# An audio tower on one core: router and expert weights issued on ScalarE's queue at the start and split by VectorE in step 0, value and switch weights loaded behind clip 2's frames

## The chip, the cores and the metric

The kernel runs on one core of one Trainium2 chip. A core has five engines with an instruction stream each: TensorE (PE; its weight loads are shown as PEld), VectorE (DVE), ScalarE (ACT), GpSimd (POOL) and SyncE (SP). They work in the order of their own streams and wait for one another by semaphores. SP issues nearly all transfers in this kernel; a transfer issued by SP or ACT runs in that engine's DMA queue, and its bytes are moved by DMA engines, of which the profile counts 16. The metric is the device time of one execution in microseconds (us), median of several runs. Before the change: 835.58 us, median of 3 runs (834.24 to 835.88).

## What is computed

32 audio clips of 40000 samples go through a small network; every token keeps 192 features, every clip 250 tokens:

```python
h = tok(x)                       # frames of 100 samples, window, DFT, power, mel filters, log, DCT, projection
h = h + attn0(layernorm(h))      # queries: tokens 0..63, keys = values: the others; softmax; output mixed by proj_w
h = h + moe(layernorm(h))        # softmax router over 8 experts (192 x 192), top 2 per token
h = h + attn1(layernorm(h))      # normalised over a whole clip, Wq, Wk, Wv, softmax over 250 tokens
h = h + switch(layernorm(h))     # encode to 64, softmax over 8 routes, top 1: w1, gelu, w2, times its probability
```

The part that matters here is the third line's weights: the router (192 x 8 and a bias) and the eight experts (192 x 1536 side by side, and a bias). All eight experts are computed for every token and mixed by weights that are zero but for two.

## The kernel before, in words

The clips are pipelined. Step j works on stage A (frames, DFT, mel, embedding) of clip j, stage B (first attention) of clip j-1, stage C (router) and X (experts) of clip j-2, N and D (second attention) of the clips behind, E (switch) and O (output) of clips j-5 and j-6. There are 38 steps; the first 8 are written out, a loop runs the middle ones, the last are written out again. Within a step, each engine's instructions stand in an order that is written by hand, and an engine that waits holds all that stands behind it in its own stream.

float32 matmuls are replaced by float16 ones: a weight matrix W is split once, at the start, into a high part, the float16 of scale*W, and a low part, the float16 of scale*W - high. The layout of a split tile is [128, 4, columns]: rows 0 to 127 of W and their low part, then rows 128 to 191 (twice, and with bias rows at 64 and 96), and theirs. So a high part takes four instructions (`high_parts`, L523 to L534: one of 128 partitions, two of 64, one of 97) and a low part two (`low_weights`, L1032 to L1039).

- **Loads.** SP issues the "front" group (identity, DFT, mel, DCT, embedding) and in step 0 and step 1 the frames of clips 0 and 1. In step 1 (L369 to L373) it then waits until GpSimd's memsets are done (`s_ones`) and issues four groups one after the other: "attention", "experts", "values", "switch". A group is a list of transfers. "experts" is four: the router's rows 0 to 127 and its other 97 rows (64 of weights, bias rows and zeros between), the experts' rows 0 to 127 (768 KB) and their other 97 rows (582 KB). The frames of clip 2 stand behind all that, in step 2 (L367).
- **Splits.** `SPLITS` (L345) says which weights are split at the end of which step: router and experts at the end of step 1, the values' and the folded query-key weights at the end of step 2, the switch weights at the end of step 3. ACT makes the high part after a wait for the group's load (L524), DVE the low part after a wait for ACT (`s_high`). PE's first router matmul, in step 2, waits for `s_split` (L887).
- **Folds.** At the end of step 0 PE multiplies wq by wk and the encoder by the switch weights (`fold_attention_and_switch`, from L722) after a wait for the "attention" group; ACT copies the results (L703 to L711).
- **Names in the profile.** Buffer and layer numbers are left out there: `w_f` is w1_f, `w_sb` is w2_sb, `b_f` is b2_f, `y_s` the float16 parts of the normalised activations that the router, the experts and later layers multiply, `y_t` the transposed activations of the first attention.

What sets the order around the change is the streams alone. SP: groups, then clip 2's frames. ACT: at the end of step 1 the high parts, and only then step 2's copies (L550, L558, L564). DVE: at the end of step 1 the low parts, and only then step 2's low part of the activations (L1043, L1044), which PE's router matmuls (L752) wait for.

Of the kernel before, what the change touches and what calls it, by code (L numbers as in the profile page):

```python
# [41 lines left out]
ALU = mybir.AluOpType  # L42
# [19 lines left out]
KB = C - KA  # L62
# [3 lines left out]
KG = BIAS_H + 1  # L66
# [7 lines left out]
EXPERT_SCALE = 64.0  # L74
# [4 lines left out]
VALUE_SCALE = 64.0  # L79
# [9 lines left out]
def tower(nc, x, dft, ident, iota, mel_w, dct_w, embed_w, attn_w, router_w, expert_w, wq, wk, wv,  # L89
# [4 lines left out]
    with ExitStack() as ctx:  # L94
        def sb(name, shape, dt=F32):
            return ctx.enter_context(nc.sbuf_tensor(name, shape, dt))
# [4 lines left out]
        def sem(name):  # L101
            return ctx.enter_context(nc.semaphore(name))
# [15 lines left out]
        router_f = sb("router_f", [128, 2, EXPERTS])  # L118
        router_h = sb("router_h", [128, 4, EXPERTS], F16)
        expert_f = sb("expert_f", [128, 2, EXPERTS * C])  # L120
        expert_h = sb("expert_h", [128, 4, EXPERTS * C], F16)
        w1_f = sb("w1_f", [128, 2, EXPERTS * HID])
        w1_h = sb("w1_h", [128, 4, EXPERTS * HID], F16)
        wv_f = sb("wv_f", [128, 2, C])
        wv_h = sb("wv_h", [128, 4, C], F16)


        qk_f = sb("qk_f", [128, 2, 256])
        qk_h = sb("qk_h", [128, 4, 256], F16)
# [111 lines left out]
        s_load = {g: sem(f"s_load_{g}") for g in ("front", "attention", "experts", "values", "switch")}  # L241
        s_ones = sem("s_ones")
        s_high = sem("s_high")
# [29 lines left out]
            sem(n) for n in ("ve_h3", "ve_y3", "ve_best", "ve_hot", "ve_out"))  # L273
        ve_moments = [sem(f"ve_moments{k}") for k in range(4)]
        ve_own = sem("ve_own")

        po_shift = {k: sem(f"po_shift{k}") for k in (0, 2)}
        po_rdev = [sem(f"po_rdev{k}") for k in range(4)]
# [5 lines left out]
        def run(eng, step):  # L284

            def at(j):  # L290
                def clip(stage):
                    b = j - STAGES[stage]
                    return b if 0 <= b < CLIPS else None
                step(j, j % 2, clip)

            for j in range(FIRST_LOOPED):
                at(j)
            with eng.Fori(FIRST_LOOPED, END_LOOPED - 1, 2) as i:
                for par in range(2):
                    step(i + par, par, lambda stage, par=par: i + (par - STAGES[stage]))  # L300
            for j in range(END_LOOPED, CLIPS + LAST):
                at(j)
# [12 lines left out]
        def old(b, back):  # L315

            return not isinstance(b, int) or b >= back

        def first(j, n):

            return isinstance(j, int) and j == n

        def weights(dst, src, bias=None):

            if bias is None:
                return [(dst[:, :, :], src.rearrange("(t p) n -> p t n", t=2))]
            return [(dst[:, 0, :], src[0:KA, :]), (dst[0:bias, 1, :], src[KA:KA + bias, :])]

        LOADS = {
            "front": [(ident_sb[:, :], ident), (dft_sb[:, :], dft), (mel_sb[0:2 * BINS, 0:MEL], mel_w),  # L330
                      (dct_sb[:, :], dct_w), (embed_in[:, :], embed_w)],
            "attention": [(iota_sb[:, :], iota), (attn_sb[:, 0, :], attn_w[0:128, :]),
                          (attn_sb[0:QUERIES + 1, 1, :], attn_w[128:C + 1, :]),
                          (enc_sb[:, :], enc_w), (switch_in[:, :], switch_w),
                          (wq_sb[:, :, :], wq.rearrange("(t p) n -> p t n", t=2)),
                          (wk_sb[:, :, :], wk.rearrange("(t p) n -> p t n", t=2))],
            "experts": weights(router_f, router_w, KG) + weights(expert_f, expert_w, KG),
# [4 lines left out]
        LOADED = {g: 16 * len(loads) for g, loads in LOADS.items()}  # L342


        SPLITS = {1: [(router_f, router_h, EXPERT_SCALE, True, "experts"),  # L345
                      (expert_f, expert_h, EXPERT_SCALE, True, "experts")],
                  2: [(wv_f, wv_h, VALUE_SCALE, False, "values"), (qk_f, qk_h, 1.0, False, "attention")],
                  3: [(switch_f, switch_h, 1.0, True, "attention"), (w1_f, w1_h, HIDDEN_SCALE, True, "switch")]}
        OUT_WEIGHTS = 3

# [3 lines left out]
        @block.sync  # L354
        def _(sp):
            for dst, src in LOADS["front"]:
                sp.dma_start(dst, src).then_inc(s_load["front"], 16)

            def step(j, par, clip):
                a, e = clip("A"), clip("O")  # L360
                if a is not None:
                    if old(a, 2):

                        sp.wait_ge(pe_frames, a - 1)
                    src = frames[a] if isinstance(a, int) else frames[bass.ds(a, 1)].rearrange(
                        "a p t n -> (a p) t n")
                    sp.dma_start(frame_sb[par][:, :, :], src[:, :, 0:FRAME]).then_inc(s_frames[par], 16)  # L367
                if first(j, 1):

                    sp.wait_ge(s_ones, 1)  # L370
                    for group in ("attention", "experts", "values", "switch"):
                        for dst, src in LOADS[group]:
                            sp.dma_start(dst, src).then_inc(s_load[group], 16)  # L373
                if e is not None:

                    sp.wait_ge(ve_out, e + 1)
                    dst = out_tokens[e] if isinstance(e, int) else out_tokens[bass.ds(e, 1)].rearrange(
                        "a p t c -> (a p) t c")
                    ep = (par + STAGES["O"]) % 2
                    sp.dma_start(dst, out_sb[ep][:, :, :]).then_inc(s_stored[ep], 16)  # L380

            run(sp, step)
            for i in range(2):

                sp.wait_ge(s_stored[i], 16 * (CLIPS // 2))
# [136 lines left out]
        def _(act):  # L522
# [13 lines left out]
            def step(j, par, clip):  # L536
# [147 lines left out]
                if e is not None:  # L684

                    act.wait_ge(ve_best, e + 1)
                    for t in range(2):
                        act.activation(route_exp[:, t, :], best[:, t, :], ACT.Exp, bias=neg_best[:, t:t + 1],
                                       accum_out=route_sum[:, t:t + 1]).then_inc(ac_route_exp, 1)
                if isinstance(j, int) and j in SPLITS:  # L690
                    act.wait_ge(s_folded, 2)
                    for split in SPLITS[j]:
                        high_parts(*split)
# [7 lines left out]
                if first(j, 0):  # L701
# [8 lines left out]
                        last = act.activation(switch_f[p:p + 1, 1, :], bank_e[p:p + 1, 0:EXPERTS], ACT.Copy)  # L710
                    last.then_inc(s_folded, 1)  # L711

            run(act, step)

        @block.tensor
# [315 lines left out]
        def _(dve):  # L1031
            def low_weights(full, parts, scale, bias):  # L1032

                dve.scalar_tensor_tensor(parts[:, 1, :], full[:, 0, :], scale, parts[:, 0, :],
                                         ALU.mult, ALU.subtract)
                low, high = (slice(0, BIAS_L + 1), 3) if bias else (slice(0, 128), 2)
                last = dve.scalar_tensor_tensor(parts[low, 3, :], full[low, 1, :], scale, parts[low, high, :],
                                                ALU.mult, ALU.subtract)
                last.then_inc(s_split, 1)  # L1039

            def low_parts(bank, parts):

                dve.tensor_tensor(parts[:, 2, :], bank[:, 0:TOKENS], parts[:, 0, :], ALU.subtract)  # L1043
                return dve.tensor_tensor(parts[0:KB, 1, :], bank[KB:128, TOKENS:2 * TOKENS],  # L1044
                                         parts[KB:128, 1, :], ALU.subtract)
# [39 lines left out]
            def step(j, par, clip):  # L1085
# [18 lines left out]
                if d is not None:  # L1104

                    dve.wait_ge(ac_xnt, d + 1)
                    low_parts(bank_d, xn_s).then_inc(ve_xnt, 1)
                if c is not None:

                    dve.wait_ge(ac_y1g, c + 1)  # L1110
                    low_parts(bank_c, y1_s[cp]).then_inc(ve_y1s, 1)
# [190 lines left out]
                if x_ is not None:  # L1302
                    combine(x_, xp, 3)

                    dve.wait_ge(ve_combined, 8 * x_ + 8)
                    statistics(2, h2[xp], x_, own)
                    own = own + 2
                if isinstance(j, int) and j in SPLITS:
                    for n_, (full, parts, scale, bias, _) in enumerate(SPLITS[j]):
                        dve.wait_ge(s_high, sum(len(SPLITS[i]) for i in SPLITS if i < j) + n_ + 1)  # L1310
                        low_weights(full, parts, scale, bias)
                if first(j, OUT_WEIGHTS):
                    dve.wait_ge(s_high, 7)
                    dve.scalar_tensor_tensor(w2_l[:, :, :], w2_sb[:, :, :], OUT_SCALE, w2_h[:, :, :],
                                             ALU.mult, ALU.subtract)
                    dve.scalar_tensor_tensor(b2_h[32:KB2, :], b2_f[32:KB2, :], OUT_SCALE, b2_h[32:KB2, :],
                                             ALU.mult, ALU.subtract).then_inc(s_split, 1)
# [4 lines left out]
            def own_before(j):  # L1322
                return before(OWN, j)

            run(dve, step)


# [57 lines left out]
```

## Time and profile before

| | us |
|---|---|
| median of 3 runs | 835.58 (834.24 to 835.88) |
| the profiled execution | 837.11 |
| its span, first to last instruction | 835.3 |
| PE busy | 769.1 (92%) |
| VectorE busy | 705.1 (84%) |
| ScalarE busy | 551.9 (66%) |
| GpSimd busy | 315.8 (38%) |
| mean granted clock of PE | 0.982 |

The span counts from the first to the last instruction that the profile records; 1.8 us of the profiled execution lie around it. Busy shares are averages over the whole span, and this kernel's first 60 us are unlike the rest, so stretches are read apart. A line of the page such as `ACT router_h L525 <- DMA expert_f` reads: the instruction of line 525 that writes router_h waited, and a transfer into expert_f was what ended the wait.

### The profile page before, as it was taken

The numbers are of one execution on the slowest core, as the hardware profiler recorded it, in microseconds if no ns is written. First come the engines' busy times: TensorE is split into PE (matmuls) and PEld (weight loads), VectorE is DVE, ScalarE is ACT, GpSimd is POOL, SyncE is SP. The second block draws the span as 40 slices with busy tenths as digits, with TensorE's granted clock in tenths as the row PEclk, the third lists the DMA queues.
The fourth block names the chain that finished last, engine by engine and source line by source line (L and its number), as shares of the span: only waits on it lengthen the run. The fifth ranks groups of instructions, "written<-read, shape, count | busy, mean of one in ns | idle before, by whom it ended". The sixth has DMA issues, their size and how long they took to land.

```text
span 835.3 us, 20818 instructions
## 1 busy us (share of the span) xinstructions
PE 769.1 (92%) x6420; PEld 681.7 (82%) x6420; DVE 705.1 (84%) x2711; ACT 551.9 (66%) x1316; POOL 315.8 (38%) x663
## 2 busy tenths in 40 slices
PE   5397999999999999999999999999999999999865
PEld 3275888888998888888898888888889888888754
DVE  1278899999999999999999999999999999998641
ACT  4346376766777776676676777676677777656653
POOL 2114344334443444334444434433444444433321
PEclk9999899999999999999999999999999999999995
DMA  3200000000000000000000000000000000000000
GB/s 98 71 6 11 1 1 16 15 17 15 15 7 7 14 14 14 14 14 14 14 12 3 13 14 14 14 14 14 14 14 4 10 14 14 9 10 11 11 14 15
DMA packets 19306, 12.86 MB, mean 15 GB/s; under 512 B 9224, under 2 KB 18816, under 8 KB 19274
## 3 DMA queue, kind: packets, MB, share of 16 engines
q1 hardware_dynamic: 19274, 12.47, 5.7%
q8 instruction: 16, 0.26, 0.1%
q14 instruction: 16, 0.13, 0.1%
HBM read 6.32 MB, written 6.14 MB: 15 GB/s over the span
## 4 chain that ended last, share of the span: by engine, by line
PE 46%; DVE 36%; issue 10%; DMA 3%; ACT 3%; DVEq 1%; POOL 1%; SPq 1%; ACTq 0%; POOLq 0%
PE bank_x L752 13%; PE bank_c L759 8%; DVE h L1076 4%; DVE h L1081 3%; DMA expert_f<-in_expert_w 3%; DVE y_s L1044 2%; DVE stats L1050 2%; DVE y L1063 2%; PE bank_b L985 2%; DVE neg_max L1205 2%; PE bank_d L759 2%; DVE qk_tl L1164 2%; PE bank_e L955 2%; DVE h L1295 2%; PE bank_d L993 2%
## 5 line engine op out<-in xcount | busy, mean ns | idle before, releaser
L752 PE MATMUL bank_x<-expert_h,y_s 128*125 128x384 f16 x1024 | 214.3, 332 | 4.2 <-DVE h L1081 4.2
L414 POOL TENSOR_SCALAR var_eps<-moments 125x2 f32<-125x2 f32 x128 | 30.3, 237 | 370.4 <-DVE moments L1057 254.2
L752 PEld LDWEIGHTS bank_x<-expert_h,y_s 128*125 128x125 f16 x1024 | 133.8, 138 | 31.1 <-DVE h L1081 10.1
L1076 DVE SCALAR_TENSOR_TENSOR h<-bank_x,mix_w,h 125x192 f32<-125x192 f32 x256 | 94.2, 408 | 3.0 <-PE bank_x L752 1.4
L418 POOL TENSOR_TENSOR rdev<-var_eps,minus_half 125x2 f32<-125x2 f32 x128 | 91.1, 712 | 10.7
L1081 DVE SCALAR_TENSOR_TENSOR h<-bank_x,mix_w,h 125x192 f32<-125x192 f32 x256 | 93.8, 408 | 0.0
L1050 DVE BATCH_NORM_STATS2 stats<-h 125x6 f32<-125x192 f32 x256 | 79.4, 352 | 6.5 <-ACT h L625 2.1
L752 PE MATMUL bank_x<-expert_h,y_g 97*125 97x384 f16 x256 | 84.9, 332 | 0.0
L759 PE MATMUL bank_c<-y_s,w_h 128*128 128x250 f16 x512 | 74.0, 273 | 4.8 <-ACT units_h L660 3.4
L759 PEld LDWEIGHTS bank_c<-y_s,w_h 128*128 128x128 f16 x512 | 50.3, 103 | 13.5 <-ACT units_h L660 4.3
L625 ACT ACTIVATE h<-bank_a 125x384 f32<-125x384 f32 x32 | 15.7, 490 | 63.4 <-PE bank_a L939 63.4
L1063 DVE TENSOR_SCALAR y<-h,moments,rdev 125x192 f32<-125x192 f32 x128 | 49.9, 430 | 4.1 <-POOL rdev L418 3.1
L843 PE MATMUL bank_e<-w_h,units_h 128*125 128x192 f16 x256 | 48.8, 250 | 1.2 <-ACT units_h L678 1.2
L844 PE MATMUL bank_e<-w_l,units_h 128*125 128x192 f16 x256 | 48.5, 249 | 0.0
L1057 DVE BATCH_NORM_AGGREGATE moments<-stats 125x2 f32<-125x6 f32 x256 | 31.7, 165 | 16.7
L485 POOL TENSOR_TENSOR units_l<-units,units_h 128x500 f16<-128x500 f32 x32 | 36.4, 1136 | 22.4 <-ACT units_h L660 22.4
L678 ACT ACTIVATE units<-bank_c 128x500 f32<-128x500 f32 x32 | 18.8, 587 | 37.5 <-PE bank_c L759 37.5
L489 POOL TENSOR_TENSOR units_l<-units,units_h 128x500 f16<-128x500 f32 x32 | 38.8, 1211 | 11.5 <-ACT units_h L678 11.5
L683 ACT ACT_TABLE_LOAD x33 | 42.3, 1283 | 0.6
L759 PE MATMUL bank_d<-xn_s,qk_h 128*128 128x250 f16 x320 | 39.9, 271 | 2.8 <-DVE xn_s L1044 2.8
L634 ACT ACTIVATE probs_d<-bank_d,neg_max 125x250 f32<-125x250 f32 x64 | 29.4, 464 | 19.2 <-DVE neg_max L1205 19.2
L652 ACT ACT_TABLE_LOAD x32 | 41.1, 1283 | 0.6
(220 smaller groups left out, 2280.9 us busy)
## 6 DMA issues: line engine op xcount, KB each, us to landing
out<-out_sb SPq DMA_DIRECT2D x32, 187.5 KB
frame_sb<-in_x SPq DMA_DIRECT2D x32, 97.7 KB
expert_f<-in_expert_w SPq DMA_DIRECT2D x1, 768.0 KB
expert_f<-in_expert_w SPq DMA_DIRECT2D x1, 582.0 KB
w_sb<-in_w SPq DMA_DIRECT2D x1, 384.0 KB
w_f<-in_w SPq DMA_DIRECT2D x1, 256.0 KB
w_f<-in_w SPq DMA_DIRECT2D x1, 210.0 KB
wv_f<-in_wv SPq DMA_DIRECT2D x1, 192.0 KB, 28.2
```

The source lines that it names most:

```text
L418: pool.tensor_tensor(rdev[k][:, :], var_eps[k][:, :], minus_half[0:T, :], ALU.pow).then_inc(po_rdev[k], 1)
L489: pool.tensor_tensor(units_l[:, 2:4, :], units[:, 2:4, :], units_h[:, 2:4, :], ALU.subtract).then_inc(po_units, 1)
L652: act.preload_act_table(ACT.Gelu)
L683: act.preload_act_table_set("natural_log_exp_and_others")
L752: last = pe.matmul(out_ap, a_, w_, start=(n == 0), stop=(n == len(five) - 1))
L759: last = pe.matmul(out_ap, w_, a_, start=(n == 0), stop=(n == len(five) - 1))
L843: pe.matmul(out_ap, units_h[:, u, half(t)], w2_h[:, u, :], start=(u == 0), stop=False)
L844: pe.matmul(out_ap, units_h[:, u, half(t)], w2_l[:, u, :], start=False, stop=False)
L1050: dve.bn_stats(stats[k][:, t, :], src[:, t, :]).then_inc(ve_own, 1)
L1063: last = dve.tensor_scalar(dst[:, t, 0:C], src[:, t, :], moments[k][:, t, 0:1], rdev[k][:, t:t + 1], ALU.subtract, ALU.mult)
L1076: dve.scalar_tensor_tensor(h2[xp][:, t, :], bank_x[t][0:T, 0:C], mix_w[xp][:, t, 2 * pair:2 * pair + 1], so_far[:, t, :], ALU.mult, ALU.ad ...
L1081: dve.scalar_tensor_tensor(h2[xp][:, t, :], bank_x[t][0:T, C:2 * C], mix_w[xp][:, t, 2 * pair + 1:2 * pair + 2], h2[xp][:, t, :], ALU.mult ...
```

## The change

Three things are altered. The four transfers of the group "experts" are taken out of SP's list of step 1 and issued by ACT, as the first things in its stream, ahead of step 0. SP's step 1 now issues only "attention"; "values" and "switch" are issued in step 2, behind the frames of clip 2. And the split of router and experts leaves `SPLITS` (and with it ACT): DVE makes both parts itself at the end of step 0, the high part with four `tensor_scalar` instructions for each of the two matrices (`high_weights`), the low part as before. A semaphore `ve_high` orders high before low. The count that the last split waits for falls from 7 to 5, as two splits fewer pass through ACT.

```diff
--- before.py
+++ after.py
@@ -273,6 +273,7 @@
             sem(n) for n in ("ve_h3", "ve_y3", "ve_best", "ve_hot", "ve_out"))
         ve_moments = [sem(f"ve_moments{k}") for k in range(4)]
         ve_own = sem("ve_own")
+        ve_high = sem("ve_high")
 
         po_shift = {k: sem(f"po_shift{k}") for k in (0, 2)}
         po_rdev = [sem(f"po_rdev{k}") for k in range(4)]
@@ -342,9 +343,7 @@
         LOADED = {g: 16 * len(loads) for g, loads in LOADS.items()}
 
 
-        SPLITS = {1: [(router_f, router_h, EXPERT_SCALE, True, "experts"),
-                      (expert_f, expert_h, EXPERT_SCALE, True, "experts")],
-                  2: [(wv_f, wv_h, VALUE_SCALE, False, "values"), (qk_f, qk_h, 1.0, False, "attention")],
+        SPLITS = {2: [(wv_f, wv_h, VALUE_SCALE, False, "values"), (qk_f, qk_h, 1.0, False, "attention")],
                   3: [(switch_f, switch_h, 1.0, True, "attention"), (w1_f, w1_h, HIDDEN_SCALE, True, "switch")]}
         OUT_WEIGHTS = 3
 
@@ -368,7 +367,10 @@
                 if first(j, 1):
 
                     sp.wait_ge(s_ones, 1)
-                    for group in ("attention", "experts", "values", "switch"):
+                    for dst, src in LOADS["attention"]:
+                        sp.dma_start(dst, src).then_inc(s_load["attention"], 16)
+                if first(j, 2):
+                    for group in ("values", "switch"):
                         for dst, src in LOADS[group]:
                             sp.dma_start(dst, src).then_inc(s_load[group], 16)
                 if e is not None:
@@ -710,6 +712,8 @@
                         last = act.activation(switch_f[p:p + 1, 1, :], bank_e[p:p + 1, 0:EXPERTS], ACT.Copy)
                     last.then_inc(s_folded, 1)
 
+            for dst, src in LOADS["experts"]:
+                act.dma_start(dst, src).then_inc(s_load["experts"], 16)
             run(act, step)
 
         @block.tensor
@@ -1037,6 +1041,13 @@
                 last = dve.scalar_tensor_tensor(parts[low, 3, :], full[low, 1, :], scale, parts[low, high, :],
                                                 ALU.mult, ALU.subtract)
                 last.then_inc(s_split, 1)
+
+            def high_weights(full, parts, scale):
+
+                dve.tensor_scalar(parts[:, 0, :], full[:, 0, :], scale, None, ALU.mult)
+                for p in (0, KB):
+                    dve.tensor_scalar(parts[p:p + KB, 2, :], full[0:KB, 1, :], scale, None, ALU.mult)
+                return dve.tensor_scalar(parts[0:KG, 3, :], full[0:KG, 1, :], scale, None, ALU.mult)
 
             def low_parts(bank, parts):
 
@@ -1305,12 +1316,20 @@
                     dve.wait_ge(ve_combined, 8 * x_ + 8)
                     statistics(2, h2[xp], x_, own)
                     own = own + 2
+                if first(j, 0):
+
+                    dve.wait_ge(s_load["experts"], LOADED["experts"])
+                    for full, parts in ((router_f, router_h), (expert_f, expert_h)):
+                        high_weights(full, parts, EXPERT_SCALE).then_inc(ve_high, 1)
+                    for n_, (full, parts) in enumerate(((router_f, router_h), (expert_f, expert_h))):
+                        dve.wait_ge(ve_high, n_ + 1)
+                        low_weights(full, parts, EXPERT_SCALE, True)
                 if isinstance(j, int) and j in SPLITS:
                     for n_, (full, parts, scale, bias, _) in enumerate(SPLITS[j]):
                         dve.wait_ge(s_high, sum(len(SPLITS[i]) for i in SPLITS if i < j) + n_ + 1)
                         low_weights(full, parts, scale, bias)
                 if first(j, OUT_WEIGHTS):
-                    dve.wait_ge(s_high, 7)
+                    dve.wait_ge(s_high, 5)
                     dve.scalar_tensor_tensor(w2_l[:, :, :], w2_sb[:, :, :], OUT_SCALE, w2_h[:, :, :],
                                              ALU.mult, ALU.subtract)
                     dve.scalar_tensor_tensor(b2_h[32:KB2, :], b2_f[32:KB2, :], OUT_SCALE, b2_h[32:KB2, :],
```

DVE's stream around the end of step 0, before. `log_s` is the low part of clip 1's log-mel values, the first thing that DVE does in step 1:

```order
L1050 BN_STATS stats<-h_0 125x6 [waits ac_h0]
L1050 BN_STATS stats<-h_0 125x6
L1057 BN_AGGR moments<-stats 125x2 [waits ve_own]
L1057 BN_AGGR moments<-stats 125x2
L1140 TENSOR_TENSOR log_s<-log_mel,log_s 40x250 [waits ac_log]
L1233 RECIPROCAL rsum_b<-bank_b 128x1 [waits pe_mix_b]
```

And DVE's stream there now, from the last instruction of clip 0's statistics on:

```order
L1068 BN_AGGR moments<-stats 125x2
L1047 TENSOR_SCALAR router_h<-router_f 128x8 [waits s_load_experts]
L1049 TENSOR_SCALAR router_h<-router_f 64x8 x2
L1050 TENSOR_SCALAR router_h<-router_f 97x8
L1047 TENSOR_SCALAR expert_h<-expert_f 128x1536
L1049 TENSOR_SCALAR expert_h<-expert_f 64x1536 x2
L1050 TENSOR_SCALAR expert_h<-expert_f 97x1536
L1038 SCALAR_TENSOR_TENSOR router_h<-router_f,router_h 128x8 [waits ve_high]
L1041 SCALAR_TENSOR_TENSOR router_h<-router_f,router_h 65x8
L1038 SCALAR_TENSOR_TENSOR expert_h<-expert_f,expert_h 128x1536 [waits ve_high]
L1041 SCALAR_TENSOR_TENSOR expert_h<-expert_f,expert_h 65x1536
L1151 TENSOR_TENSOR log_s<-log_mel,log_s 40x250 [waits ac_log]
```

Twelve instructions and a wait for the experts' load now stand between clip 0's statistics and all that DVE does in step 1; at the end of step 1 the four low-part instructions are gone.

SP's stream from the last two transfers of "attention" on, before:

```order
L373 DMA wq_sb<-in_wq 96x2x192
L373 DMA wk_sb<-in_wk 96x2x192
L373 DMA router_f<-in_router_w 128x8
L373 DMA router_f<-in_router_w 97x8
L373 DMA expert_f<-in_expert_w 128x1536
L373 DMA expert_f<-in_expert_w 97x1536
L373 DMA wv_f<-in_wv 128x2x192
L373 DMA w_f<-in_w 128x512
L373 DMA w_f<-in_w 105x512
L373 DMA w_sb<-in_w 128x4x192
L373 DMA b_f<-in_b 40x192
L367 DMA frame_sb<-in_x 125x2x100 [waits pe_frames] x5
```

And now:

```order
L371 DMA wq_sb<-in_wq 96x2x192
L371 DMA wk_sb<-in_wk 96x2x192
L366 DMA frame_sb<-in_x 125x2x100 [waits pe_frames]
L375 DMA wv_f<-in_wv 128x2x192
L375 DMA w_f<-in_w 128x512
L375 DMA w_f<-in_w 105x512
L375 DMA w_sb<-in_w 128x4x192
L375 DMA b_f<-in_b 40x192
L366 DMA frame_sb<-in_x 125x2x100 [waits pe_frames] x4
```

The frames of clip 2 are the first of the five frame transfers that stood last before; nine transfers stood ahead of them behind wk, and now none. ACT's stream, not shown, begins with the four transfers of "experts" ahead of its first table load, and loses the eight high-part instructions between step 1's last (L671) and step 2's first (L550).

## Rows read from the trace of the kernel before

**Rows 1.** Busy time by stretch: length, each engine's busy us, granted clock, DMA share, GB/s.

```profile
20.00:40.00 20.00, 8.07 (x27) 5.72 (x25) 4.84 (x17) 6.82 (x16) 3.21 (x7) 1.00 0.25 74
200.00:400.00 200.00, 196.58 (x1711) 177.44 (x1709) 185.62 (x724) 142.94 (x345) 81.24 (x167) 1.00 0.05 13
```

**Rows 2.** The chain that ended last, from its start: start us, us, what.

```profile
9.03 28.04 DMA expert_f<-in_expert_w
...
42.15 1.49 ACT expert_h L531
43.67 1.62 DVE expert_h L1034
45.35 1.75 DVE expert_h L1037
...
48.00 1.20 PE bank_c L752 x10
```

**Rows 3.** Transfers that SP issued, from the timeline: start us, us, instruction.

```profile
0.73 0.42 SPq L357 DMA_DIRECT2D ident_sb<-in_ident  x1
2.75 0.80 SPq L367 DMA_DIRECT2D frame_sb<-in_x  x2
8.27 1.05 SPq L373 DMA_DIRECT2D expert_f<-in_expert_w  x2
9.37 7.25 SPq L373 DMA_DIRECT2D wv_f<-in_wv  x1
```

**Rows 4.** Moved bytes by stretch, columns as in rows 1.

```profile
10.75:11.25 0.50, 0.04 (x1) 0.07 (x2) 0.32 (x1) 0.00 (x0) 0.00 (x0) 1.00 0.80 307
28.00:30.00 2.00, 0.12 (x1) 0.00 (x0) 1.22 (x5) 0.15 (x1) 1.47 (x5) 1.00 0.06 25
```

**Rows 5.** Steps 0 and 1 on the timeline, idle time and its releaser in brackets.

```profile
4.46 1.28 ACT L544 ACT_TABLE_LOAD   x1 [4.46 <-POOL neg_top L407]
11.72 1.19 PEld L728 LDWEIGHTS bank_b<-wk_sb,wq_sb 96*128 96x128 f32 x4
13.37 0.25 DVE L1057 BATCH_NORM_AGGREGATE moments<-stats 125x2 f32<-125x6 f32 x2
25.05 0.41 DVE L1140 TENSOR_TENSOR log_s<-log_mel,log_s 40x250 f16<-40x250 f32 x1 [11.43 <-ACT log_s L589]
30.93 1.30 DVE L1063 TENSOR_SCALAR y<-h,moments,rdev 125x192 f32<-125x192 f32 x2 [1.42 <-POOL rdev L418]
```

**Rows 6.** The start of step 2 on the timeline.

```profile
41.26 0.66 PE L815 MATMUL bank_a<-ident_sb,frame_sb 125*100 125x125 f32 x2 [13.13 <-DMA frame_sb<-in_x]
42.33 0.44 PEld L768 LDWEIGHTS bank_c<-ident_sb,y 125*128 125x128 f32 x2
42.95 0.62 PE L770 MATMUL bank_c<-ident_sb,y 125*128 125x125 f32 x2
44.27 0.58 ACT L564 ACTIVATE y_s<-bank_c 128x500 f16<-128x500 f32 x1
44.86 0.38 ACT L565 ACTIVATE y_g<-bank_c 64x250 f16<-64x250 f32 x1
47.02 0.41 DVE L1043 TENSOR_TENSOR y_s<-bank_c,y_s 128x250 f16<-128x250 f32 x1
```

**Rows 7.** DVE's groups by form: xcount | busy us, mean ns of one | idle before.

```profile
L1063 DVE TENSOR_SCALAR y<-h,moments,rdev 125x192 f32<-125x192 f32 x128 | 49.9, 430 | 4.1 <-POOL rdev L418 3.1
...
L1173 DVE TENSOR_SCALAR denom<-denom 125x2 f32<-125x2 f32 x32 | 5.4, 169 | 1.1
...
L1093 DVE MEMSET y_g<- 1x250 f16 x3 | 0.8, 267 | 4.7 <-POOL neg_top L407 4.5
```

**Rows 8.** PE around step 4's start, one stretch: the columns of rows 1.

```profile
87.00:90.00 3.00, 3.00 (x12) 2.28 (x11) 2.55 (x15) 1.55 (x6) 0.00 (x0) 0.50 0.01 3
```

**Rows 9.** The same four expert matmuls there and 8 us later, from the timeline.

```profile
86.44 1.52 PE L752 MATMUL bank_x<-expert_h,y_s 128*125 128x384 f16 x4
...
94.23 0.81 PE L752 MATMUL bank_x<-expert_h,y_s 128*125 128x384 f16 x4
```

## The prediction

> **What bounds the kernel now.** I read the stretches first. Between 200 and 400 us PE is busy 196.58 of 200 us, so the middle has nothing to gain and the change does not touch it; from 20 to 40 us PE is busy 8.07 of 20 and DVE 4.84 [rows 1]. The change can only move the time at which the pipeline is full. So I read the chain of waits from its start: one transfer, the second part of expert_f (97 rows, 582 KB), holds it for 28.04 us from 9.03 to 37.07; then ACT's high parts (end 43.64), DVE's low parts (43.67 to 47.10), the low part of the activations, and PE's router matmuls at 48.00 [rows 2]. A second wait lies beside it: PE stood 13.13 us until 41.26 for clip 2's frames [rows 6], which were queued behind all weights.
>
> Why the transfer is slow can be read from the bytes. The first part of expert_f, 128 rows and larger, moves at 307 GB/s with 0.80 of the 16 DMA engines busy; from 28 to 30 us, with nothing else moving, the rate is 25 GB/s and the share 0.06, which is one engine of 16 [rows 4]. 582 KB (596 thousand bytes) at 25 GB/s is 24 us. So it is a serial transfer on one DMA engine, and its issue time is not what makes it long.
>
> I count everything to one event that both programs have: the start of DVE's low part of step 2's activations (y_s, L1043), at 47.02 before [rows 6]. From there on both programs do the same work in the same order, and a shift of this event is taken to last to the end.
>
> **When the expert weights land now.** ACT does nothing before 4.46 [rows 5], so four issues cost it nothing. SP's first issue starts at 0.73 and its issues take 0.4 to 0.5 us each [rows 3]; the fourth on ACT starts near 2.3 (estimate). With the 28.04 us of rows 2 it lands at 30.4: the early end, if nothing competes. The late end adds what else must pass the same DMA engine. Before, that was mostly done earlier or came later: from the issue of the first frames at 2.75 to that of the experts at 8.27 (5.5 us for front loads, frames of clips 0 and 1 and "attention") [rows 3], and from 37.07 to 41.26 (4.2 us, the other weights and clip 2's frames) [rows 2, 6]. All of it in between gives 40.1. I take 35.9: the first 5.5 us are queued within 8 us of the start and must share, the rest is issued behind and mostly waits. That is 1.2 us earlier than before, for an issue 6.7 us earlier.
>
> No run here shows two queues at once. The Trainium skill ("DMA: Bandwidth & Descriptors", section on issuing engines not being separate DMA queues) says that transfers started by different engines run on the same 16 DMA engines and interleave, so that a second issuing engine saves only issue time. By that rule the landing is the one that I take; without it, 30.4 and a sum 5.5 us lower.
>
> **DVE's pass.** DVE reaches its new wait at about 13.6, after clip 0's statistics [rows 5], and stands there for some 22 us. This is the added wait. Behind it on DVE stands log_s of clip 1 (25.05 before), which PE's embedding matmuls need, and so all of step 1 to its normalised output. After landing DVE does:
> - Router, high: 4 instructions of 8 columns; the nearest row is 0.17 for a tiny tensor_scalar [rows 7], overlapped 0.15 each: 0.6.
> - Experts, high: 4 of 1536 columns. Not in this trace. Upper bound: the low part of the same columns, 1.75 [rows 2]. Lower bound: a memset of 250 columns takes 0.267 [rows 7]; with 0.06 taken off and put back as fixed, 1.33. The tensor_scalar on 192 float32 columns takes 0.430 [rows 7], which points up. I take 1.5: 6.0 (5.3 to 7.0).
> - Router low 0.3, experts low 43.67 to 47.10 = 3.4 [rows 2], two semaphore waits 0.2 (estimates but for the 3.4).
>
> Sum 10.5. The page "VectorE: DVE Perf Modes" of the Trainium skill (tier table) gives a float32 tensor_scalar from SBUF twice the base rate; the 0.430 us for 192 columns here does not show it. By the page the four would be 0.9 each (estimate) and the sum 2.4 us lower.
>
> ACT loses its high parts, which ran from the landing at 37.07 to 43.64 [rows 2]; the same work now lies behind the landing on DVE, about as dear (6.6 us either way). That trade is worth nothing.
>
> **From there to y_s.** Step 1's rest ran from log_s at 25.05 to the end of y at 32.23 [rows 5]: 7.2 us, a ping-pong of PE, ACT, DVE and GpSimd that does not shorten. Before, it lay in the shadow of the expert load. Now it comes after it: that is the core of my forecast. Then step 2's transposes of y (42.33 to 43.57 [rows 6]) and ACT's two copies (44.27 to 45.24, with 0.1 for each hand-over): 2.4 us. Clip 2's frames no longer hold PE, but PE would only wait for y instead.
>
> y_s starts at landing + 10.5 + 7.2 + 2.4 = landing + 20.1; at 35.9 that is 56.0, against 47.02: **9.0 us later**. The break-even landing is 26.9. Against the profiled execution's 837.11 the sum is 846.1; that execution lies 1.5 above the shown median, so against 835.58 it is **844.6 us**. At the ends: landing 30.4 with 5.3 for the high part gives 49.8, +2.8; 40.1 with 7.0 gives 61.2, +14.2.
>
> The other edits cost nothing: values and switch weights are needed first by ACT's split at the end of step 2, long after they land even if the shared engine delays them by 10 us; if they came after 58 us, they would hold the end of step 2.
>
> **A term that I leave at zero.** From 87 to 90 us the granted clock was 0.50, the lower of its two levels [rows 8], and four expert matmuls took 1.52 us there against 0.81 later [rows 9]. PE work on the chain in that low stretch is about 7.2 us, so it cost some 3.5. Moved starts may lose or repeat this: up to 3.5 us either way.
>
> **Rivals.**
> 1. *The tail lands early* (other side). On a queue of its own the 97-row part is not held to one engine. For: the first part moved at 307 GB/s [rows 4]. Against: the 0.06 share belongs to that shape of transfer, which is unchanged. Landing at 22 gives y_s at 42.1, 4.9 us sooner, 830.7. It decides from a landing of 26.9 on. Chance 0.10.
> 2. *Little competition.* Landing at 30.4, the low bound for the high parts, and the low clock of rows 8 not repeated: +2.8 - 3.5, 834.9, within the noise. For: SP's transfers are small beside the 24 us. Against: they pass the same engine first. Chance 0.09.
> 3. *Starvation.* Rows of 6 KB on ACT's queue alternate with SP's rows of 0.4 to 0.8 KB, and "attention" lands late. PE's fold started at 11.72 and log_s 13.3 us later [rows 5], so attention decides from 46.4 - 13.3 = 33.1 on. Landing at 40: log_s at 53.3 and 6.9 us more than my sum, 851.5. For: attention stands behind frames of many small rows. Against: it is issued within 8 us. Chance 0.17.
>
> That the change does not do what it says has no room: the order shows the moves.
>
> **How the numbers follow.** Forecast 0.64, rivals 0.10, 0.09, 0.17. About 0.2% (1.7 us) is what a measurement can tell from no change. Faster 0.10 (rival 1), same 0.09 (rival 2), slower 0.81 (forecast and rival 3). My own bounds give +2.8 to +14.2, 838.4 to 849.8. The range takes in rival 2's clock and half of rival 3's spread: 836.0 to 853.5; rival 1 and the far end of rival 3 are left out.
>
> **What the profile would show.** Right: a DVE wait at L1047 for expert_f of over 15 us, ended between 30 and 40; the 25 GB/s stretch lasting as long as before; log_s of clip 1 directly behind the split, near 46; PE idle before the embedding matmuls of step 1, not before the frames of clip 2. The expert tensor_scalar rows give 0.9 or 1.5 to 1.75. Wrong: a landing below 27; DVE's wait short; or a PE start of step 0 well after 5.7, which would mean that ACT's rows hold up SP's.

## The result, and the profile after

The change made the kernel slower: 904.9 us, median of 4 runs (903.86 to 905.76), against 835.48 for the kernel before in the same session. The ratio is 1.0833, 95% interval 1.0814 to 1.0852, so 69.6 us (the ratio less 1, times 835.6). The forecast was 844.6 us, in a range from 836.0 to 853.5.

| | before | after |
|---|---|---|
| median, us | 835.48 | 904.9 |
| span of the profiled execution | 835.3 | 904.0 |
| PE busy | 769.1 (92%) | 800.5 (89%) |
| VectorE busy | 705.1 (84%) | 710.9 (79%) |
| ScalarE busy | 551.9 (66%) | 544.3 (60%) |
| mean granted clock of PE | 0.982 | 0.931 |
| y_s of step 2 starts | 47.02 | 55.09 |

VectorE did 6 us more work and PE the same work in 31 us more. Two lines of the page differ in kind. First the kernel before (granted clock in 40 slices, then the queue that brings instructions: packets, MB, share):

```profile
PEclk9999899999999999999999999999999999999995
q14 instruction: 16, 0.13, 0.1%
```

And the kernel after:

```profile
PEclk9979899999898997989899897989999897999996
q14 instruction: 71, 0.58, 0.2%
```

The clock dips again and again all through the middle, where the change edits nothing, and 55 more packets of instructions were fetched during the run.

**The start.** VectorE's timeline of the kernel after, in steps 0 to 2 (start us, us, instruction, idle before and its releaser):

```profile
32.17 0.70 DVE L1047 TENSOR_SCALAR router_h<-router_f 128x8 f16<-128x8 f32 x1 [3.21 <-DMA expert_f<-in_expert_w]
...
33.21 0.95 DVE L1047 TENSOR_SCALAR expert_h<-expert_f 128x1536 f16<-128x1536 f32 x1
34.08 1.91 DVE L1049 TENSOR_SCALAR expert_h<-expert_f 64x1536 f16<-64x1536 f32 x2
36.01 0.96 DVE L1050 TENSOR_SCALAR expert_h<-expert_f 97x1536 f16<-97x1536 f32 x1
...
38.70 1.75 DVE L1041 SCALAR_TENSOR_TENSOR expert_h<-expert_f,expert_h 65x1536 f16<-65x1536 f32 x1
45.62 0.41 DVE L1151 TENSOR_TENSOR log_s<-log_mel,log_s 40x250 f16<-40x250 f32 x1 [5.17 <-ACT log_s L591]
55.09 0.42 DVE L1054 TENSOR_TENSOR y_s<-bank_c,y_s 128x250 f16<-128x250 f32 x1 [2.27 <-ACT y_g L567]
```

The experts had landed by 32.17; the split ended 8.3 us later, at 40.45. But log_s of clip 1 did not follow it: VectorE stood another 5.17 us. What it waited for is seen on PE, in the rows that waited for transfers:

```profile
7.68 0.86 PE L723 MATMUL bank_b<-embed_in,dct_sb 14*41 14x192 f32 x2 [7.68 <-DMA embed_in<-in_embed_w]
21.08 0.66 PE L819 MATMUL bank_a<-ident_sb,frame_sb 125*100 125x125 f32 x2 [12.54 <-DMA frame_sb<-in_x]
33.86 1.62 PE L732 MATMUL bank_b<-wk_sb,wq_sb 96*128 96x192 f32 x4 [6.44 <-DMA wk_sb<-in_wk]
```

The front loads came at 7.68, the first frames at 21.08, and "attention" at 33.86 (before: the fold's weight loads started at 11.72 [rows 5]). On SP one issue explains the last:

```profile
4.81 13.60 SPq L371 DMA_DIRECT2D attn_sb<-in_attn_w  x2
...
22.70 4.06 SPq L371 DMA_DIRECT2D wk_sb<-in_wk  x1
```

The first of these in the kernel before:

```profile
4.80 0.88 SPq L373 DMA_DIRECT2D attn_sb<-in_attn_w  x2
```

Before, the issue of wk started before that of the experts at 8.27 [rows 3]; now SP stood 13.60 us in the issue of two small transfers (145 KB together) that took 0.88. The only thing new beside it was ScalarE's expert transfers: they held up SP's queue, and q1 below tests this by itself. So step 1 is late by two parallel waits, VectorE's split and "attention", and the second ended last.

**The middle.** VectorE's timeline at the start of one pass of the loop in the kernel after:

```profile
230.00 0.25 DVE L1068 BATCH_NORM_AGGREGATE moments<-stats 125x2 f32<-125x6 f32 x2
233.29 0.42 DVE L1054 TENSOR_TENSOR xn_s<-bank_d,xn_s 128x250 f16<-128x250 f32 x1 [3.04 <-issue]
235.54 0.42 DVE L1055 TENSOR_TENSOR xn_s<-bank_d,xn_s 64x250 f16<-64x250 f32 x1 [1.84 <-issue]
236.00 0.42 DVE L1054 TENSOR_TENSOR y_s<-bank_c,y_s 128x250 f16<-128x250 f32 x1
```

"issue" means that no wait shown in the profile explains the gap. It comes ahead of the first two vector instructions of a loop pass, about 52 us apart. VectorE's waits from 200 to 700 us (total, times, longest), first before, where these instructions hardly wait:

```profile
DVE xn_s L1043 <- issue: 2.6, 11, 0.3
```

then after:

```profile
DVE xn_s L1054 <- issue: 25.6, 9, 3.0
DVE xn_s L1055 <- issue: 17.0, 9, 2.1
```

Nine passes in 500 us, with 2.8 and 1.9 us each. From 55 us on, the two lines hold 52.1 us over 11 passes. PE waits for xn_s (from 55 us on, its matmuls into bank_d stood 38.5 us for it; before, 2.8), and its granted clock falls behind the gap. In the pass shown PE stood still from 232.64 to 236.02; from 237 to 243 us the clock was 0.50, the lower of its two levels, and then 1.00 again. Two stretches of this pass and a longer one (kernel after, columns as in rows 1):

```profile
230.00:235.00 5.00, 2.64 (x24) 2.18 (x21) 0.67 (x3) 1.67 (x5) 1.71 (x6) 1.00 0.01 3
235.00:240.00 5.00, 3.98 (x25) 3.52 (x26) 4.05 (x13) 0.68 (x1) 1.16 (x2) 0.62 0.03 7
...
200.00:400.00 200.00, 185.94 (x1522) 166.90 (x1520) 166.63 (x641) 126.38 (x307) 75.25 (x154) 0.92 0.05 13
```

The last row answers to the second of rows 1: PE was busy 196.58 of those 200 us at clock 1.00, now 185.94 at 0.92. The chain that ended last goes through both gaps of a pass:

```profile
230.19 3.00 issue
233.70 1.84 issue
```

### The profile page after: what moved, and what is told of

Same layout as the page of the kernel before. It is cut to its first block, busy times and chain, and to the rows that moved or that the text cites. A ratio compares the mean times of both kernels' runs of the same rounds, so it can differ in the third digit from the quotient of the medians.

```text
span 904.0 us, 20817 instructions
## 1 busy us (share of the span) xinstructions
PE 800.5 (89%) x6420; PEld 707.3 (78%) x6420; DVE 710.9 (79%) x2719; ACT 544.3 (60%) x1308; POOL 314.7 (35%) x663
## 4 chain that ended last, share of the span: by engine, by line
PE 54%; DVE 26%; issue 13%; SPq 2%; ACT 2%; DMA 1%; POOL 1%; DVEq 1%; ACTq 0%; POOLq 0%
PE bank_x L756 16%; PE bank_c L763 8%; PE bank_d L763 4%; DVE h L1087 3%; DVE h L1092 3%; DVE stats L1061 2%; PE bank_c L756 2%; PE bank_b L989 2%; SPq L371 2%; DVE y L1074 2%; PE bank_d L921 2%; DVE h L1306 2%; PE bank_d L997 1%; PE bank_e L959 1%; PE bank_b L865 1%
## 5 line engine op out<-in xcount | busy, mean ns | idle before, releaser
L756 PE MATMUL bank_x<-expert_h,y_s 128*125 128x384 f16 x1024 | 226.4, 346 | 3.2 <-DVE h L1092 3.2
L756 PEld LDWEIGHTS bank_x<-expert_h,y_s 128*125 128x125 f16 x1024 | 141.6, 145 | 32.2 <-DVE h L1092 7.3
L756 PE MATMUL bank_x<-expert_h,y_g 97*125 97x384 f16 x256 | 88.2, 345 | 0.0
L763 PE MATMUL bank_d<-xn_s,qk_h 128*128 128x250 f16 x320 | 50.6, 317 | 38.5 <-DVE xn_s L1055 38.5
L763 PEld LDWEIGHTS bank_d<-xn_s,qk_h 128*128 128x128 f16 x320 | 34.5, 112 | 52.6 <-DVE xn_s L1055 42.7
L597 ACT ACTIVATE qk_th<-bank_d,clip_rvar 128x500 f16<-128x500 f32 x32 | 21.7, 677 | 66.2 <-PE bank_d L763 66.2
L448 POOL COPY h<-h 125x384 f32<-125x384 f32 x32 | 18.7, 584 | 90.1 <-DVE out_sb L1144 84.3
L756 PEld LDWEIGHTS bank_x<-expert_h,y_g 97*125 97x125 f16 x256 | 36.9, 144 | 8.4
```

The costliest lines, as they stand in the source:

```text
L756: last = pe.matmul(out_ap, a_, w_, start=(n == 0), stop=(n == len(five) - 1))
L763: last = pe.matmul(out_ap, w_, a_, start=(n == 0), stop=(n == len(five) - 1))
```

## The experiments

All of them do the whole computation. Two theories stood for the gaps. F: they are instruction fetch. VectorE's code ahead of the loop is 8 instructions longer after the change, so the loop lies elsewhere in the instruction memory. S: they come from the later start, which left the steps in another rhythm.

The Trainium skill ("Runtime: NRT & Kernel Launch", section "Instruction fetch mechanics") states that an engine other than PE holds two blocks of 256 instructions, and that a taken branch out of these two stalls for a fetch. VectorE's loop has 264 instructions in the built program, 8 more than a block, so nearly everywhere it touches two blocks, and at 7 of 256 places (an estimate from the block size that the Trainium skill gives) three. Where a block ends is taken from the kernel after, whose second gap stands ahead of its second vector instruction. By this count the kernel before started 3 instructions short of the bad places, and +3 to +9 instructions lie in them; the runs below try +2, +3, +8 and +12.

### Before, with eight more instructions: p8_before_longer

```diff
+        scratch = sb("scratch", [1, 64])
...
+                    for i in range(8):
+                        dve.memset(scratch[:, i:i + 1], 0.0)
```

The memsets stand in VectorE's step 0, nothing else is changed.

> The kernel before with eight tiny memsets of an unused tile added to DVE's stream in step 0, nothing else; so DVE's code ahead of the loop is as much longer as the change makes it. Theory F (code fetch: DVE's loop, 264 instructions long, now lies so that its first instructions must be fetched again in every iteration): DVE idles about 3 us and 2 us at the loop's first two instructions in each of 12 iterations as in the changed kernel, and the time rises by 50 to 62 us, to 886 to 898. Rival S (the changed start leaves the engines in a slower rhythm that the loop keeps): no such idle, 835 to 837.

Measured: 896.02 us, ratio 1.0722 (1.07 to 1.0744). y_s of step 2 started at 47.03, as before (47.02). VectorE's waits from 200 to 700 us:

```profile
DVE xn_s L1044 <- issue: 28.5, 10, 3.0
DVE xn_s L1045 <- issue: 19.2, 10, 2.0
```

The gaps are those of the kernel after, without a single edit of the change and without a later start. S falls.

### After, with four more: a4_after_longer

```diff
+        scratch = sb("scratch", [1, 64])
...
+                    for i in range(4):
+                        dve.memset(scratch[:, i:i + 1], 0.0)
```

> The changed kernel with four such memsets more in DVE's step 0, so that its loop starts four instructions later in the code. Theory F: the idle at the loop's first instructions goes, the start-up's 8 us stay: 842 to 846. Rival S: 903 to 906, since the start is the same.

Measured: 845.44 us, ratio 1.0108 (1.0088 to 1.0129). More code, and 60 us less: the loop has moved past the bad places. Instruction packets fell from 71 to 16, and y_s of step 2 came at 55.52. What is left, 9.0 us, is what the change costs with its loop at a harmless place.

### The edge: p2_before_longer and p3_before_longer

As p8, with two and with three memsets.

> The kernel before with two memsets more. Theory F, with blocks of 256 instructions and a boundary where the changed kernel's second idle stands: the loop's last instruction is then the last of its block, still 835 to 837. If the boundary is elsewhere by one or two instructions: 886 to 898. Rival S: 835 to 837.

> The kernel before with three memsets more. Theory F: the loop's last instruction is the first of a third block, and the time rises by 50 to 62 us, to 886 to 898. Rival S: 835 to 837.

Measured: 837.3 us, ratio 1.0016 (1.0002 to 1.003), and 887.83 us, ratio 1.0618 (1.0592 to 1.0644). One instruction that writes one number costs 50 us. The unused tile is in p2 too, so it is not the cause. VectorE's timeline at a loop start of p3 shows where the second gap has gone:

```profile
223.38 0.42 DVE L1044 TENSOR_TENSOR xn_s<-bank_d,xn_s 128x250 f16<-128x250 f32 x1 [3.99 <-issue]
223.81 0.42 DVE L1045 TENSOR_TENSOR xn_s<-bank_d,xn_s 64x250 f16<-64x250 f32 x1
...
225.71 0.67 DVE L1064 TENSOR_SCALAR y<-h,moments,rdev 125x192 f32<-125x192 f32 x2 [0.60 <-issue]
```

With five instructions fewer ahead of the loop than in p8, the second gap stands three vector instructions later, ahead of y instead of the second xn_s (the other two of the five are register instructions in the built program, which the profile does not count as busy). The gap belongs to a place in the code and not to an instruction or its data. Instructions came in 71 packets in each of the three kernels that have the gaps, five more for each of 11 passes, and in 16 or 17 in all others. That is fetch. The edge between +2 and +3 agrees with the count from the Trainium skill's blocks; of the upper edge the runs show only that +8 is bad and +12 is not.

### The queue alone: q1_act_queue_old_split

The kernel before, with the transfers of the change (experts on ScalarE's queue, values and switch behind clip 2's frames) but split as before at the end of step 1.

```diff
-                    for group in ("attention", "experts", "values", "switch"):
+                    for group in ("attention",):
...
+            for dst, src in LOADS["experts"]:
+                act.dma_start(dst, src).then_inc(s_load["experts"], 16)
```

> The changed kernel's transfers (experts first on ACT's queue, values and switch weights behind clip 2's frames), but the split as before: ACT's high parts and DVE's low parts at the end of step 1. Theory (SP's transfers are starved beside ACT's, so attention lands near 34 and y of step 1 is ready near 52.8; then ACT 5.9 us and DVE 3.4 us): low part of the activations at 60 to 61.5, time 848 to 852. Rival (the split on DVE is what delays step 1 in the changed kernel): without it step 1 is earlier, 838 to 843.

Measured: 849.63 us, ratio 1.0167 (1.0144 to 1.019). VectorE's timeline:

```profile
45.12 0.41 DVE L1146 TENSOR_TENSOR log_s<-log_mel,log_s 40x250 f16<-40x250 f32 x1 [16.77 <-ACT log_s L593]
...
60.66 0.41 DVE L1049 TENSOR_TENSOR y_s<-bank_c,y_s 128x250 f16<-128x250 f32 x1
```

log_s of clip 1 came at 45.12, as late as in the kernel after (45.62), with no split ahead of it. The queue alone makes step 1 late: SP's issue of the two small transfers took 12.91 us here, and r1 below, which differs from q1 only in the queue of the experts, shows no delay.

### VectorE's early split alone: t1_sp_dve_split

The kernel after with the four memsets of a4, and with the experts issued on SP again, behind "attention".

```diff
-                    for dst, src in LOADS["attention"]:
...
+                    for group in ("attention", "experts"):
...
-            for dst, src in LOADS["experts"]:
-                act.dma_start(dst, src).then_inc(s_load["experts"], 16)
...
+                    for i in range(4):
+                        dve.memset(scratch[:, i:i + 1], 0.0)
```

> The kernel after with four more memsets (so that the loop starts a block later, as in a4_after_longer), but the expert and router weights issued on SP's queue behind "attention" again, in step 1; VectorE's split in step 0 and the values and switch weights behind clip 2's frames stay. Before, on this queue, the expert weights had landed by 37.2. Theory (VectorE's wait inherits the landing): VectorE's split ends 8.3 us after the landing, as in the kernel after, so at about 45.4; the rest of step 1 follows it, y_s of step 2 comes at about 55, and the time is 843 to 846. Rival (only the competition with ScalarE's queue costs anything, and VectorE's place for the split is free): y_s near 47, 835 to 838.

Measured: 844.46 us, ratio 1.0103 (1.0086 to 1.012). VectorE's timeline:

```profile
36.93 0.17 DVE L1047 TENSOR_SCALAR router_h<-router_f 128x8 f16<-128x8 f32 x1 [23.25 <-DMA expert_f<-in_expert_w]
...
42.94 1.75 DVE L1041 SCALAR_TENSOR_TENSOR expert_h<-expert_f,expert_h 65x1536 f16<-65x1536 f32 x1
44.71 0.41 DVE L1153 TENSOR_TENSOR log_s<-log_mel,log_s 40x250 f16<-40x250 f32 x1
...
54.18 0.42 DVE L1054 TENSOR_TENSOR y_s<-bank_c,y_s 128x250 f16<-128x250 f32 x1 [2.26 <-ACT y_g L569]
```

Here no second queue competes, and the wait in step 0 alone costs as much: log_s stands directly behind the split. So either half of the change delays step 1 by itself. Together they cost 9 us and not 14 + 8.6, since the two waits run side by side, and the early split takes away the split at the end of step 1 that q1 still pays.

### The order of the other loads: r1_order_only

The kernel before, with values and switch issued behind clip 2's frames, nothing else.

> The kernel before with one part of the change: values and switch weights issued behind clip 2's frames, the experts as before on SP's queue in step 1. Theory (the experts' landing and the splits behind it set the start of step 2, the late frames lie beside them): the wait for the frames goes, the low part of step 2's activations still starts at 46 to 47.1, and the time is 835 to 837. Rival (the wait of 13 us for clip 2's frames held the start too): 1 to 6 us faster, 830 to 835.

Measured: 835.2 us, ratio 0.9996 (0.9985 to 1.0008). This part of the change is worth nothing, as predicted.

### The tail of one row: s1_before_tail and s2_after_tail

If the 97-row transfer is slow because it runs on one DMA engine [rows 4], cutting it into 96 rows and one should cure it. The edit also cuts the router's 97 rows and the 105 rows of a switch weight:

```diff
-            return [(dst[:, 0, :], src[0:KA, :]), (dst[0:bias, 1, :], src[KA:KA + bias, :])]
+            return [(dst[:, 0, :], src[0:KA, :]), (dst[0:96, 1, :], src[KA:KA + 96, :]),
+                    (dst[96:bias, 1, :], src[KA + 96:KA + bias, :])]
```

> The kernel before with each transfer of 97 or 105 rows cut into one of 96 rows and one of the rest, nothing else. Theory (97 rows go through one of 16 DMA engines, 96 through all): experts land at 14 to 17 instead of 37, ACT's high parts follow y of step 1 (30.9 to 36.8), DVE's low parts to 40.4, low part of step 2's activations near 40.5 instead of 47.0: 828 to 831. Rival (one queue's transfers are that slow whatever their shape): 835 to 837.

Measured on the kernel before: 828.55 us, ratio 0.9914 (0.9891 to 0.9938). y_s of step 2 moved from 47.02 to 40.57, and SP's next issue took 0.39 us, where it had taken 7.25 [rows 3]:

```profile
9.93 0.39 SPq L374 DMA_DIRECT2D wv_f<-in_wv  x1
```

> The changed kernel with four memsets more in DVE's step 0 (so that its loop does not fetch again) and each transfer of 97 or 105 rows cut into 96 and the rest. Theory: experts land at 9 to 14, SP's transfers are hardly held up, DVE's split (8.3 us) ends near 23 in the shadow of step 0, and the low part of step 2's activations starts near 35 to 37: 823 to 826, faster than before. Rival (a second queue starves SP's small transfers whatever the shape): attention late again, 838 to 845.

Measured on the kernel after with four memsets: 832.15 us, ratio 0.9959 (0.9945 to 0.9974), missing the expected 823 to 826. The first frames still landed late, at 11.53 against 5.7, since ScalarE's experts go first. And GpSimd was slow beside VectorE's split. GpSimd's timeline in s2:

```profile
19.88 1.77 POOL L422 TENSOR_TENSOR rdev<-var_eps,minus_half 125x2 f32<-125x2 f32 x1
21.73 0.90 POOL L432 TENSOR_TENSOR shift<-moments,rdev 125x2 f32<-125x2 f32 x1
```

The same two take 0.71 and 0.20 where VectorE waits (in b1, below). VectorE's high parts ran from 19.32 to 23.46 in s2. From the statistics to ScalarE's y the chain took 4.5 us against 2.15 in b1, so it lost 2.4; with the 5.8 of the frames that is all of the 8.1 us by which s2 comes behind b1 at y_s.

### What keeps the gain: b1_sp_tail

t1's version with the cut transfers: experts on SP behind "attention", split by VectorE in step 0.

> As t1_sp_dve_split, and the transfers of 97 and 105 rows cut into 96 rows and the rest. Theory: with the rest of one row no longer on a single engine's queue, the expert weights land at 15 to 17, VectorE's split ends by 25, beside the wait for the log-sum of clip 1 that step 1 has anyway, y_s of step 2 comes at about 35, and the time is 822 to 825, below s1_before_tail's 828.55, since the split at the end of step 1 is gone. Rival (GpSimd's operations take two to four times as long beside VectorE's split, as in s2_after_tail, and hold up step 0 and 1): y_s at 38 to 42, 827 to 831.

Measured: 824.24 us, ratio 0.9855 (0.9837 to 0.9872), faster than both kernels. VectorE's timeline:

```profile
16.25 0.17 DVE L1048 TENSOR_SCALAR router_h<-router_f 128x8 f16<-128x8 f32 x1 [2.62 <-DMA expert_f<-in_expert_w]
...
22.95 1.75 DVE L1042 SCALAR_TENSOR_TENSOR expert_h<-expert_f,expert_h 65x1536 f16<-65x1536 f32 x1
25.07 0.41 DVE L1154 TENSOR_TENSOR log_s<-log_mel,log_s 40x250 f16<-40x250 f32 x1 [0.37 <-ACT log_s L594]
34.55 0.42 DVE L1055 TENSOR_TENSOR y_s<-bank_c,y_s 128x250 f16<-128x250 f32 x1 [2.26 <-ACT y_g L570]
```

The split ends at 24.70, and log_s comes at 25.07, as before the change (25.05 [rows 5]): the split is hidden, and step 2 starts 12.5 us sooner. GpSimd's chain had just ended when the split began:

```profile
14.11 0.71 POOL L423 TENSOR_TENSOR rdev<-var_eps,minus_half 125x2 f32<-125x2 f32 x1
14.90 0.20 POOL L433 TENSOR_TENSOR shift<-moments,rdev 125x2 f32<-125x2 f32 x1
```

### All runs beside the event that the prediction counted to

The last column is the ratio less 1, times 835.6.

| kernel | y_s of step 2, against 47.02 | instruction packets | time against before, us |
|---|---|---|---|
| b1_sp_tail | -12.5 | 16 | -12.1 |
| s1_before_tail | -6.5 | 16 | -7.2 |
| s2_after_tail | -4.3 | 16 | -3.4 |
| r1_order_only | -0.4 | 17 | -0.3 |
| p2_before_longer | -0.5 | 16 | +1.3 |
| t1_sp_dve_split | +7.2 | 17 | +8.6 |
| a4_after_longer | +8.5 | 16 | +9.0 |
| q1_act_queue_old_split | +13.6 | 16 | +14.0 |
| p3_before_longer | -0.3 | 71 | +51.6 |
| p8_before_longer | 0.0 | 71 | +60.3 |
| after | +8.1 | 71 | +69.6 |

In the eight rows with 16 or 17 packets the time follows the event within 2 us. The three with 71 lie 52 to 62 us above that.

## Why the prediction was wrong

**The step that failed** is the one that turned the event into a time: "From there on both programs do the same work in the same order, and a shift of this event is taken to last to the end." Order and work are the same, but the place of the code is not. Twelve new instructions in step 0, four low parts gone from step 1: VectorE's loop starts 8 instructions further on and, by the count above, touches a third block. That is 60.6 us (the difference of the ratios of after and a4, times 835.6). VectorE's gaps hold 49.1 us of it (52.1 less the 3.0 in a4). The other 11 stand, for the most part, in VectorE's waits for PE and ScalarE from 55 us on: for neg_max 5.9 us against 1.1 in a4, for log_s 5.7 against 2.3, for top 6.8 against 5.3. PE's lower clock alone does not explain them: in p3 its mean was as low (0.930, here 0.931), and the time lies only 3 us above the gaps (51.6 against 48.6). Why is left open. The reading that the change does not touch the middle [rows 1] is the same mistake; none of the rivals had it, and no row of the kernel before shows how near the loop stood to the edge.

**The start, point by point.** The forecast of 56.0 for y_s is close to the 55.09 measured, and 844.6 us to a4's 845.44, but only by luck, because errors cancel:

- *Landing 35.9.* Measured 32.17, 3.7 sooner: the term for competition was too large for the experts. It was SP's queue that gave way.
- *DVE at its wait by 13.6, to stand some 22 us.* It came there at 28.96 and stood 3.21: the late frames had held up step 0 itself. "DVE's wait short" was one of the prediction's signs of being wrong.
- *High parts 1.5 us each.* Measured 0.95 (rows 33.21 to 36.01 above). This agrees with the 0.9 that the prediction estimated from the Trainium skill ("VectorE: DVE Perf Modes", tier table), and the 0.430 us of a 192-column instruction in rows 7 was a bad guide to 1536 columns. The sum of the pass was 10.5 and came out at 8.3.
- *log_s directly behind the split.* It came 5.17 us later. This is rival 3's mechanism: "attention" landed at 33.86, and its log_s 11.8 us later. The rival got 0.17 and its own figure, 851.5, was too high, since it took a landing at 40 and 13.3 us to log_s. The sign that the prediction named for it, a PE start of step 0 well after 5.7, is there: 21.08.
- *The rest of step 1 and the hand-over to y_s, 7.2 + 2.4.* Measured 9.47 from log_s to y_s.

So -3.73 - 2.22 + 5.17 - 0.13 makes the -0.91 between 55.09 and 56.0.

- *Values and switch cost nothing*: shown by r1. *The low clock of rows 8, left at zero*: in a4 the time moved by 9.0 and the event by 8.5, so it was worth little there.
- *Rival 1, an early tail,* did not happen on ScalarE's queue, where the experts landed at 32.17. The transfer's shape was the cause: cut, it landed by 16.25 in b1 on SP's queue, where it landed at 36.93 uncut (t1).

## What to carry to other kernels

An edit ahead of a loop also moves the loop's code: count each engine's instructions ahead of it and in it, and when a change loses time evenly in a part that it does not touch, look at the instruction queue's packets and at "issue" gaps at the loop's first instructions, then add a few dummy instructions. A wait put into an in-order stream inherits the landing of what it waits for, so first make the transfer fast (here one row cut off), and then move the work. Here the large rows on a second queue delayed the small, urgent ones on the first; b1 left them in one queue in order of need.

## What the hardware showed that was not expected

- One vector instruction more ahead of the loop (p2 to p3) costs 50 us, two fetch gaps per pass of together 4.6 us in p3, 4.8 in p8 and 4.7 in the kernel after.
- `tensor_scalar` from float32 to float16 on 1536 columns takes 0.95 us with a constant as its scalar, and 0.43 on 192 columns with scalars from memory [rows 7].
- GpSimd's instruction on 125x2 values takes 1.77 us instead of 0.71 beside these. The Trainium skill ("SBUF — State Buffer", section "SBUF: two separate sides") says that GpSimd blocks for a whole VectorE instruction in one of the two-port modes; the rows agree with a wait of about one such instruction of 0.95 us. GpSimd was held so in s2. In b1 it was the other way round: VectorE's router_h of 97x8 took 0.87 us instead of 0.17 and ended at 17.55, with GpSimd's L459 (16.59 to 17.52). Neither was tested by itself.
- A transfer of 97 rows took 28.04 us [rows 2], and SP's next issue stood 7.25 [rows 3]; cut into 96 rows and one, the next issue took 0.39, and the time fell by 7.2 us by cutting such transfers alone (s1).
